# Fetching each weight chunk as two half-width transfers in a graph-attention and ternary-FFN kernel

### Which function is being tuned?

```python
q = x @ wq.T + bq
k = x @ wk.T + bk
v = x @ wv.T + bv
q2 = (q @ wiq.T + biq).reshape(N, H, D).transpose(1, 0, 2)
k2 = (k @ wik.T + bik).reshape(N, H, D).transpose(1, 0, 2)
v2 = (v @ wiv.T + biv).reshape(N, H, D).transpose(1, 0, 2)
...
scores = jnp.einsum('hnd,hmd->hnm', q2, k2) * scale + mask[None]
attn = jax.nn.softmax(scores, axis=-1)
out = jnp.einsum('hnm,hmd->hnd', attn, v2)
...
return out @ wo.T + bo
...
x_int = jnp.clip(jnp.round(x / scale), -QB, QB)
w = ternary_weight.astype(jnp.float32) - 1.0
return jnp.einsum('bsi,oi->bso', x_int * scale, w) + bias
```

### Which lines change?

Each chunk is fetched by two transfers, the first of its columns 0 to 511 and the second of 512 to 1023, into the same slot; a transfer has 128 rows of 2 KB. Both count on the semaphore of the slot, so whoever waits for a chunk waits for 32 counts. The same replacement of 16 by 32 is made at all four waits for a chunk (GpSimd, ScalarE, TensorE, VectorE). W is 512 and F is 1024.

```diff
-                if g < PROJ:
-                    sp.dma_start(slots[:, g % SLOTS, :], w_proj[g // T, g % T]).then_inc(landed[g % SLOTS], 16)
-                else:
-                    sp.dma_start(slots[:, g % SLOTS, :].bitcast(I32),
-                                 w_ternary[g - PROJ]).then_inc(landed[g % SLOTS], 16)
+                for cols in (slice(0, W), slice(W, F)):
+                    if g < PROJ:
+                        sp.dma_start(slots[:, g % SLOTS, cols], w_proj[g // T, g % T, :, cols]).then_inc(
+                            landed[g % SLOTS], 16)
+                    else:
+                        sp.dma_start(slots[:, g % SLOTS, cols].bitcast(I32),
+                                     w_ternary[g - PROJ, :, cols]).then_inc(landed[g % SLOTS], 16)
...
             def weights_landed(g):
-                pe.wait_ge(landed[g % SLOTS], 16 * (g // SLOTS + 1))
+                pe.wait_ge(landed[g % SLOTS], 32 * (g // SLOTS + 1))
```

More of the change, by code:

```diff
@@ L280, in _ @@
                 g = PROJ + j
-                pool.wait_ge(landed[g % SLOTS], 16 * (g // SLOTS + 1))
+                pool.wait_ge(landed[g % SLOTS], 32 * (g // SLOTS + 1))
                 nc.gpsimd.tensor_scalar(w_bf[:, j, :], slots[:, g % SLOTS, :].bitcast(I32), -1.0, 1.0, ALU.add,
@@ L353, in convert @@
                 g = PROJ + j
-                act.wait_ge(landed[g % SLOTS], 16 * (g // SLOTS + 1))
+                act.wait_ge(landed[g % SLOTS], 32 * (g // SLOTS + 1))
                 nc.scalar.activation(w_bf[:, j, :], slots[:, g % SLOTS, :].bitcast(I32), ACT.Copy,
@@ L683, in sum_weights @@
                 g = WO + j
-                dve.wait_ge(landed[g % SLOTS], 16 * (g // SLOTS + 1))
+                dve.wait_ge(landed[g % SLOTS], 32 * (g // SLOTS + 1))
                 nc.vector.tensor_reduce(w_sum[:, j, :], slots[:, g % SLOTS, :].rearrange("p (k o) -> p k o", k=T), AX.X,
```

### What does the profiler show before the change?

The page is one execution under the profiler, slowest core; times in us unless marked ns, Lnnn a source line. Parts: engine busy times, 40 slices in busy tenths (PEclk is TensorE's granted clock), DMA queues, the critical chain, the costliest instruction groups (busy, mean ns, idle before and its releaser), DMA issues.

```text
span 119.4 us, 4748 instructions
## 1 busy us (share of the span) xinstructions
PE 102.7 (86%) x2125; PEld 93.5 (78%) x2125; DVE 56.1 (47%) x137; ACT 40.9 (34%) x117; POOL 19.3 (16%) x33
## 2 busy tenths in 40 slices
PE   3999999897988979796979998992898995999880
PEld 1459989797978969796969897991796895998780
DVE  0634924414504690880006800069796835244862
ACT  4015321524322425122213476552121422771340
POOL 4005300303002920000000022221433000000200
PEclk9999999999999999999999999999999999999999
DMA  3899999999999999999999999999961000000003
GB/s 101 249 373 420 419 408 413 402 410 405 412 402 408 406 409 404 405 409 404 410 405 412 405 409 405 410 405 412 409 272 52 0 5 0 5 0 5 0 5 132
DMA packets 10323, 35.27 MB, mean 295 GB/s; under 512 B 1408, under 2 KB 1792, under 8 KB 10304
## 3 DMA queue, kind: packets, MB, share of 16 engines
q1 hardware_dynamic: 10160, 34.94, 74.4%
q10 hardware_dynamic: 144, 0.04, 0.1%
HBM read 34.58 MB, written 0.39 MB: 293 GB/s over the span
## 4 chain that ended last, share of the span: by engine, by line
PE 80%; DVE 7%; issue 7%; ACT 2%; POOL 1%; DVEq 0%; POOLq 0%
PE proj_ps L392 63%; PE mid L374 5%; DVE w_sum L685 3%; PE mid L456 2%; PE mid L545 2%; PE mid L421 2%; PE mid L430 1%; PE mid L479 1%; PE mid L439 1%; DVE x_sum L689 1%; PE turn_ps L446 1%; DVE res L742 1%; PE mid L529 1%; DVE stat L723 1%; ACT att L311 1%
## 5 line engine op out<-in xcount | busy, mean ns | idle before, releaser
L392 PE MATMUL proj_ps<-act_t,slots 128*64 128x96 f32 x768 | 35.0, 247 | 3.4 <-issue 3.4
L392 PE MATMUL proj_ps<-xn_t,slots 128*64 128x96 f32 x768 | 35.0, 247 | 2.6 <-issue 2.3
L392 PEld LDWEIGHTS proj_ps<-act_t,slots 128*64 128x64 f32 x768 | 32.9, 137 | 4.5 <-issue 4.3
L392 PEld LDWEIGHTS proj_ps<-xn_t,slots 128*64 128x64 f32 x768 | 32.7, 137 | 4.2 <-issue 3.7
L296 ACT ACTIVATE act_t<-proj_ps,small_sb 128x96 f32<-128x96 f32 x24 | 8.2, 340 | 25.2 <-PE proj_ps L392 25.2
L608 DVE COPY_PREDICATED winner<-att 96x384 f32<-96x384 uint32 x12 | 9.3, 773 | 8.2 <-ACT att L304 7.4
L392 PE MATMUL proj_ps<-out_t,slots 128*64 128x96 f32 x256 | 11.5, 246 | 1.2 <-DVE base L715 1.2
L392 PEld LDWEIGHTS proj_ps<-out_t,slots 128*64 128x64 f32 x256 | 10.9, 137 | 1.4 <-issue 1.4
L296 ACT ACTIVATE qk<-proj_ps,small_sb 128x96 f32<-128x96 f32 x16 | 5.4, 340 | 18.2 <-PE proj_ps L392 18.2
L685 DVE TENSOR_REDUCE w_sum<-slots 128x8 f32<-128x1024 f32 x8 | 9.5, 1207 | 0.0
L595 DVE TENSOR_TENSOR dst_hot<-const_sb,edges_f 128x576 bf16<-128x576 f32 x4 | 3.0, 759 | 12.6 <-PE mid L421 10.9
(11 more groups left out here) (107 smaller groups left out, 98.1 us busy)
## 6 DMA issues: line engine op xcount, KB each, us to landing
slots<-in_w_proj SPq DMA_DIRECT2D x56, 512.0 KB, 15.4
slots<-in_w_ternary SPq DMA_DIRECT2D x8, 512.0 KB, 15.5
x<-in_x SPq DMA_DIRECT2D x2, 192.0 KB, 3.0
x_t<-in_x_turned SPq DMA_DIRECT2D x1, 384.0 KB, 15.6
out<-res SPq DMA_DIRECT2D x2, 192.0 KB, 1.9
const_sb<-in_const SPq DMA_DIRECT2D x1, 160.5 KB, 4.2
edges_sb<-in_edges SPq DMA_DIRECT2D x1, 36.0 KB, 5.8
small_sb<-in_small ACTq DMA_DIRECT2D x1, 34.5 KB, 3.1
```

The source lines that it names most:

```text
L392: mm = nc.tensor.matmul(proj_ps[c:c + D, g % 2, 0:N], slots[:, g % SLOTS, k * P + c:k * P + c + D], operand[:, k, :], start=(k == 0), stop ...
```

### How long did it take before?

| what | value |
|---|---|
| time, median of 3 runs | 121.54 us (120.59 to 121.75) |
| the profiled execution's own time | 121.27 us |
| its span in the trace | 119.4 us |
| TensorE matmul busy | 102.7 us, 86% |
| VectorE / ScalarE / GpSimd busy | 56.1 / 40.9 / 19.3 us |
| granted TensorE clock | 1.0 of full speed |
| DMA | 35.27 MB, 10323 packets |

### What was expected?

It took TensorE, not the weights, to set the end in the projections, with 5.7 us of issue pauses. Of 121.5 us it took off 2 for shorter pauses, giving 119.5 us, range 116.5 to 122.2.

### Faster or slower?

The edit cost 1.1% of the run time.

The changed kernel took 122.56 us (median of 4, 122.09 to 122.81), the kernel before 121.06 us beside it (median of 4, 120.40 to 121.75). The ratio is 1.011, 95% interval 1.006 to 1.017: slower by 1.3 to 1.5 us. Its profiled execution took 122.81 us with a span of 120.9 us, 1.5 us more than the span before.

The account below looks back on a forecast made before the run.

Parts of the forecast that it names:

- instruction fetches that come late because they share 16 saturated DMA engines with the weights: In the projection stages, TensorE's ten issue pauses, 5.7 us in all, up to 1.0 us each, are late instruction fetches.
- If a fetch waits behind a stretch of weight rows, that stretch is now half as long: In the projections, the change may halve the weight rows an instruction fetch waits behind, so TensorE's pauses shrink.
- shrink by a third to a half: TensorE's 5.7 us of issue pauses in the projections shrink so that 2 to 3 us go, nearly all on the path.
- if the line is counted otherwise, nothing goes: The case for the projections in which halved rows do not shorten a fetch's wait and no pause time is saved.
- Somewhat more cost per byte for the engines: On the 16 DMA engines, the halved transfers cost more per byte; TensorE would starve only below about 322 GB/s.
- The rival named: In the projections, engines cost 0.3 us more a chunk, weights come every 1.58 us, pauses stay: 123.5 us; slower given 0.16.

### Why was the prediction wrong?

It forecast 119.5 us, a gain of 2 us, and the kernel took 122.56 us against 121.06, a loss of 1.1%. The main cause of the loss: TensorE's pauses for its next instructions, which cost 6.6 us of its chain before, grew to 8.0 us in place of shrinking. Each fetch of instructions begins only after some 1.5 MB of weights have passed through the DMA engines, and rows of 2 KB pass more slowly than rows of 4 KB (386 against 408 GB/s; 1538 against 1421 us of engine time for the same bytes). With the transfer left whole and only its rows cut to 2 KB the kernel took 122.36 us, 1.0% more than before (interval 0.5 to 1.6%).

- It read the pauses "as instruction fetches that come late because they share 16 saturated DMA engines with the weights": right. They recur every 256 instructions or so, and with the weight traffic all but taken away TensorE ran 352 matmul records with no pause. The Trainium skill, "Runtime: NRT & Kernel Launch", section "Instruction fetch mechanics", states blocks of 16 KiB, 256 instructions, fetched while the block before is executed, at a cost mostly hidden; the trace agrees on the size (17 packets of 16 KB) and shows the fetch not hidden, up to 1.1 us a block in the changed kernel, while the weights fill the engines.
- "If a fetch waits behind a stretch of weight rows, that stretch is now half as long", and 5.7 us of pauses would "shrink by a third to a half": this is the step that failed. There is such a line, but cutting the rows does not halve it: it holds as many bytes as before. In the packet records of eight blocks of 256 instructions between 23 and 76 us the fetch began, on average, 3.83 us after TensorE had begun the block before, when 385 rows of 4 KB had started (1.57 MB); in the changed kernel 3.92 us after it, when 732 rows of 2 KB had (1.52 MB). The prediction had named this case ("if the line is counted otherwise, nothing goes") and taken the other. The Trainium skill, "DMA: Bandwidth & Descriptors", section "Queues, rings and completion order", has each engine go round its queues and change only at a packet's end, a packet there being several descriptors; if such packets shrank with the rows, that ought to help, and no run here shows that it does.
- "Somewhat more cost per byte for the engines": the cost was seen and put in the wrong place. It was weighed against TensorE's demand for weights, where there was room (386 GB/s against 322 that would starve it, and no waits between 18 and 78 us), and not against the other user of the same engines, the fetches that wait behind the weights.
- The rival named, weights every 1.58 us, TensorE starved and 123.5 us, came nearer in time but was not what happened: a chunk took 1.36 us. TensorE did wait once, 0.77 us for chunk 2, but in an execution in which it had begun 0.94 us earlier than the one before; with only the first twelve chunks halved the kernel took 121.29 us against 121.61 us, ratio 0.998 (0.994 to 1.003), so the start is not where the time went.

The line shows in four other profiles with full engines too. The fetch began 3.83 us after the block with only the first chunks halved (4 KB rows), 3.87 and 3.97 us with 2 KB rows, each with 1.5 to 1.6 MB, and 5.5 us for 1.4 MB where transfers to 64 partitions moved only some 260 GB/s. With the weight traffic all but taken away three fetches began within 0.15 us of the block. Between the kernel before and the changed one the fetch itself (1.08 and 1.09 us) and the time from its end to the next product (1.40 us in both) hardly changed, so the later start makes up 0.09 of the 0.10 us by which the mean pause of these blocks grew (0.69 to 0.80 us); with whole transfers and 2 KB rows it is 0.04 of 0.10, and most of the rest came after the fetch.

The size fits. Over the same 46 us of TensorE's work three profiles with 2 KB rows needed 46.92, 46.97 and 47.17 us, two with 4 KB rows 46.14 and 46.36 us: 0.77 us between the means, all of it in the pauses. The three pauses before that stretch make up another 0.56 us between before and after, but nothing like it in the other two profiles with 2 KB rows, so that part may be scatter. Nor is it the clock: with a mean granted clock of 1.0 the kernel with whole transfers and 2 KB rows took 121.54 to 122.28 us in three executions, the kernel before 119.84 to 121.19 us in six.

What stays open is why the line holds some 1.5 MB, and why single pauses differ by 0.2 to 0.5 us from profile to profile while others repeat to 0.01 us. An attempt to double the count of transfers with 4 KB rows told nothing of that count, because halves of 64 partitions run at 240 GB/s. With five profiles of one execution each the shares of single pauses are not settled; the times of the kernels are.

### What carries over to other kernels?

When the DMA engines are full, whatever else uses them waits behind what is queued there, here TensorE's instruction stream behind some 1.5 MB of weights. Cutting the same bytes finer does not shorten such a line, and if it costs the engines time (read share times span) it lengthens the wait; so look not only at whether the weights are ahead. Keep rows long there (4 KB were better than 2 KB), and look for "issue" pauses at even distances, here some 126 matmuls with their weight loads, 256 instructions: they tell that the instruction supply is late. What took the pauses away here was less weight traffic in line; no run tried that in a kernel that still does all its work.

### What did the runs show of the hardware?

- A fetch of 256 instructions for TensorE (one packet of 16 KB) began 3.8 to 4.0 us on average after TensorE had begun the block before where the engines were full of weights, and within 0.15 us of it where no weights were in line.
- Transfers to 64 partitions moved 240 GB/s where those to 128 partitions moved 408 GB/s, with all engines occupied: with each chunk cut by partitions the kernel took 143.9 us at the least, against 121.19 us.
- 32 transfers of 16 partitions, queued behind whole chunks, took 20.0 us each from issue to landing in the median, and while they drained TensorE stood still for 6.15 us for want of instructions; that fetch began 8.0 us after the block before.
- In the run with rows of 1 KB the sync queue issued a transfer every 0.47 us; at 128 KB a transfer that is a limit of 0.131 MB / 0.47 us = 279 GB/s, under what the engines can do (408 GB/s with rows of 4 KB).
